# Scaling the rows of x by dinv instead of the rows of the strips, in a normalised-adjacency product with residual and layer norm

**Trace summary.** How to read it: one execution, slowest core, us unless ns; L and a number is a source line. 1 busy time by engine, 2 the same in 40 slices (tenths; PEclk the granted TensorE clock), 3 DMA queues, 4 the chain that set the end, 5 groups by cost and what they waited for, 6 DMA issues and landing times.

```text
span 174.1 us, 2153 instructions
## 1 busy us (share of the span) xinstructions
PE 168.2 (97%) x781; PEld 139.9 (80%) x781; DVE 104.4 (60%) x209; ACT 52.4 (30%) x72; POOL 22.5 (13%) x40
## 2 busy tenths in 40 slices
PE   6999999999999999999999999999999999999990
PEld 6977888888888887777778888888888888888990
DVE  6697997957998639184154537445374453742523
ACT  2134444424344357372171122111221112210002
POOL 1213432422441000000000101011010110101101
PEclk9999999999999999999999999999999999999999
DMA  5999999999964800013011021311213121011011
GB/s 171 398 414 416 412 402 406 412 179 274 412 189 93 269 32 2 0 26 70 0 37 35 0 70 66 109 60 60 97 40 110 60 60 60 13 51 60 0 60 60
DMA packets 9130, 24.75 MB, mean 142 GB/s; under 512 B 1158, under 2 KB 1542, under 8 KB 9120
## 3 DMA queue, kind: packets, MB, share of 16 engines
q1 hardware_dynamic: 8688, 24.01, 40.1%
q10 hardware_dynamic: 432, 0.61, 1.0%
HBM read 20.32 MB, written 2.88 MB: 133 GB/s over the span
## 4 chain that ended last, share of the span: by engine, by line
PE 97%; DVE 1%; POOL 0%; issue 0%; ACT 0%; POOLq 0%; DVEq 0%
PE bank L638 19%; PE bank L637 19%; PE bank L636 19%; PE bank L678 10%; PE bank L682 9%; PE bank L687 9%; PE bank L633 4%; PE bank L643 3%; PE bank L642 3%; ACT xs L439 0%; DVE stats L617 0%; DVE xs L626 0%; POOL ident L310 0%; DVE mv L556 0%; POOL ident L307 0%
## 5 line engine op out<-in xcount | busy, mean ns | idle before, releaser
L638 PE MATMUL bank<-u_hi,w_lo 128*128 128x512 f32 (+1 forms) x96 | 35.6, 371 | 0.0
L637 PE MATMUL bank<-u_lo,w_hi 128*128 128x512 f32 (+1 forms) x96 | 35.6, 371 | 0.0
L636 PE MATMUL bank<-u_hi,w_hi 128*128 128x512 f32 (+1 forms) x96 | 35.6, 371 | 0.0
L407 ACT ACTIVATE w_hi<-AT 128x640 fp32r<-128x640 f32 x22 | 16.2, 739 | 50.7 <-PE bank L643 28.0
L636 PE MATMUL bank<-v_hi,w_hi 128*128 128x512 f32 (+2 forms) x62 | 23.7, 382 | 0.0
L637 PE MATMUL bank<-v_lo,w_hi 128*128 128x512 f32 (+2 forms) x62 | 23.7, 382 | 0.0
L638 PE MATMUL bank<-v_hi,w_lo 128*128 128x512 f32 (+2 forms) x62 | 23.7, 382 | 0.0
L543 DVE TENSOR_TENSOR xs<-bank,xs 128x512 f32<-128x512 f32 x10 | 6.9, 692 | 23.8 <-PE bank L643 23.8
L536 DVE TENSOR_TENSOR w_lo<-AT,w_hi 128x640 fp32r<-128x640 f32 x22 | 17.9, 818 | 5.0 <-ACT w_hi L407 5.0
L636 PEld LDWEIGHTS bank<-u_hi,w_hi 128*128 128x128 f32 x96 | 18.1, 188 | 3.2
L637 PEld LDWEIGHTS bank<-u_lo,w_hi 128*128 128x128 f32 x96 | 18.1, 189 | 3.1
(11 more groups left out here) (65 smaller groups left out, 182.2 us busy)
## 6 DMA issues: line engine op xcount, KB each, us to landing
AT<-in_adjt SPq DMA_DIRECT2D x9, 677.0 KB, 16.7
xs<-in_x SPq DMA_DIRECT2D x21, 256.0 KB, 4.7
ring_early<-in_adj SPq DMA_DIRECT2D x7, 677.0 KB, 17.1
out<-xs SPq DMA_DIRECT2D x11, 256.0 KB, 2.0
ring_own<-in_adj SPq DMA_DIRECT2D x2, 677.0 KB, 12.2
AT<-in_adjt ACTq DMA_DIRECT2D x2, 256.0 KB, 4.4
ring_own<-in_adj SPq DMA_DIRECT2D x2, 256.0 KB, 4.1
t_hi<-t_hi SPq DMA_DIRECT2D x2, 253.9 KB
```

Of the source, the lines that this page charges most:

```text
L407: nc.scalar.activation(at_part(w_hi, i, h), at_source(i, h), ACT.Copy).then_inc(h_hi_done, 1)
L636: nc.tensor.matmul(dst, hi, v_high, start=first, stop=False)
L637: nc.tensor.matmul(dst, hi, v_low, start=False, stop=False)
L638: return nc.tensor.matmul(dst, lo, v_high, start=False, stop=last)
```

**Timings so far.**

| | us |
|---|---|
| time, median of 3 runs (lowest to highest) | 176.2 (176.04 to 176.91) |
| the profiled execution: its time | 176.18 |
| its span, first to last instruction | 174.1 |
| TensorE matmuls busy | 168.2 (97%) |
| VectorE busy | 104.4 (60%) |
| ScalarE busy | 52.4 (30%) |
| GpSimd busy | 22.5 (13%) |

**Reference program.**

```python
# x: 1354 x 512, adj: 1354 x 1354, A = adj, C = adj (all fp32)
S    = (A + A.T) * 0.5 + I
deg  = sum(S, axis=1)
dinv = where(deg > 0, deg ** -0.5, 0)
y    = C @ (dinv[:, None] * S * dinv[None, :]) @ x
out  = layernorm(x + y)            # over the 512 columns, eps 1e-5
```

**Patch.** dinv now scales the rows of x (`v_hi`, `v_lo`), and the words of the strips are split from the unscaled sums. `w_high` waits for the sums, no longer for dinv, and stands before `x_high` on ScalarE; `x_high` waits for dinv, and `x_low` waits for `x_high` as before. For strip 0 the work that had been shared between VectorE and ScalarE on the strip (`w_first`) is shared on x (`x_first`). The strips' high words are made in fewer pieces.

```diff
     def hi_pieces(k):
-        return ((256, SW),) if k == 0 else ((0, 256), (256, SW)) if k < 3 else ((0, SW),)
+        return ((0, 512), (512, SW)) if k == 0 else ((0, SW),)
...
             def x_high(d):
                 k, e = LOADS[d], d % NX
                 p = rows(k)
+
+                c0 = DH if d == 0 else 0
                 act.wait_ge(x_here[e], x_landed(d))
-                nc.scalar.activation(v_hi[:p, k, :], xs[:p, e, :], ACT.Copy).then_inc(x_hi_done, 1)
+                act.wait_ge(dinv_done, d + 1)
+                nc.scalar.activation(v_hi[:p, k, c0:D], xs[:p, e, c0:D], ACT.Copy,
+                                     scale=dinv[:p, k:k + 1]).then_inc(x_hi_done, 1)
 
             def w_high(d):
                 k = LOADS[d]
-                act.wait_ge(dinv_done, d + 1)
...
                 wait_slot1(act, k)
-                for c0, c1 in hi_pieces(k):
-                    nc.scalar.activation(slot1(w_hi, k, c0, c1), ring_strip(d, P, c0, c1), ACT.Copy,
-                                         scale=dinv[:, k:k + 1]).then_inc(w_hi_done, 1)
+                for n, (c0, c1) in enumerate(hi_pieces(k)):
+
+                    act.wait_ge(s_done, s_count(d) - len(chunks(d)) + n + 1)
+                    nc.scalar.activation(slot1(w_hi, k, c0, c1), ring_strip(d, P, c0, c1),
+                                         ACT.Copy).then_inc(w_hi_done, 1)
...
             for d in range(NT):
+                w_high(d)
                 x_high(d)
-                w_high(d)
...
                 dve.wait_ge(x_hi_done, d + 1)
-                nc.vector.tensor_tensor(v_lo[:p, k, :], xs[:p, e, :], words(v_hi[:p, k, :]),
-                                        ALU.subtract).then_inc(x_lo_done, 1)
+                if d == 0:
+                    dve.wait_ge(x_first_done, 1)
+                nc.vector.scalar_tensor_tensor(v_lo[:p, k, :], xs[:p, e, :], dinv[:p, k:k + 1], words(v_hi[:p, k, :]),
+                                               ALU.mult, ALU.subtract).then_inc(x_lo_done, 1)
...
-            def w_first():
+            def x_first():
+                dve.wait_ge(x_here[0], 16)
                 dve.wait_ge(dinv_done, 1)
-                nc.vector.tensor_scalar(slot1(w_hi, 0, 0, 256), ring_strip(0, P, 0, 256), dinv[:, 0:1], None,
-                                        ALU.mult).then_inc(w_first_done, 1)
+                nc.vector.tensor_scalar(v_hi[:, 0, 0:DH], xs[:, 0, 0:DH], dinv[:, 0:1], None,
+                                        ALU.mult).then_inc(x_first_done, 1)
...
                 for c0, c1 in lo_pieces(k):
-                    if k == 0 and c0 == 0:
-                        dve.wait_ge(w_first_done, 1)
-                    else:
-                        dve.wait_ge(w_hi_done, all_of(hi_pieces, k))
-                    nc.vector.scalar_tensor_tensor(slot1(w_lo, k, c0, c1), ring_strip(d, P, c0, c1),
-                                                   dinv[:, k:k + 1], words(slot1(w_hi, k, c0, c1)), ALU.mult,
-                                                   ALU.subtract).then_inc(w_lo_done, 1)
+                    dve.wait_ge(w_hi_done, all_of(hi_pieces, k))
+                    nc.vector.tensor_tensor(slot1(w_lo, k, c0, c1), ring_strip(d, P, c0, c1),
+                                            words(slot1(w_hi, k, c0, c1)), ALU.subtract).then_inc(w_lo_done, 1)
```

More of the change, by code:

```diff
@@ L146, in gcn_residual_layernorm_kernel @@
         x_lo_done = sem("x_lo_done")
-        w_first_done = sem("w_first_done")
+        x_first_done = sem("x_first_done")
         w_hi_done = sem("w_hi_done")
@@ L378, in x_high @@
                 p = rows(k)
+                c0 = DH if d == 0 else 0
                 act.wait_ge(x_here[e], x_landed(d))
-                nc.scalar.activation(v_hi[:p, k, :], xs[:p, e, :], ACT.Copy).then_inc(x_hi_done, 1)
+                act.wait_ge(dinv_done, d + 1)
+                nc.scalar.activation(v_hi[:p, k, c0:D], xs[:p, e, c0:D], ACT.Copy,
+                                     scale=dinv[:p, k:k + 1]).then_inc(x_hi_done, 1)
             def w_high(d):
                 k = LOADS[d]
-                act.wait_ge(dinv_done, d + 1)
                 if k == T:
-                    nc.scalar.activation(t_hi[:TAIL, :N], ring_strip(d, TAIL, 0, N), ACT.Copy,
-                                         scale=dinv[:TAIL, k:k + 1]).then_inc(t_hi_done, 1)
+                    act.wait_ge(s_done, s_count(d))
+                    nc.scalar.activation(t_hi[:TAIL, :N], ring_strip(d, TAIL, 0, N), ACT.Copy).then_inc(t_hi_done, 1)
                     return
                 wait_slot1(act, k)
-                for c0, c1 in hi_pieces(k):
-                    nc.scalar.activation(slot1(w_hi, k, c0, c1), ring_strip(d, P, c0, c1), ACT.Copy,
-                                         scale=dinv[:, k:k + 1]).then_inc(w_hi_done, 1)
+                for n, (c0, c1) in enumerate(hi_pieces(k)):
+                    act.wait_ge(s_done, s_count(d) - len(chunks(d)) + n + 1)
+                    nc.scalar.activation(slot1(w_hi, k, c0, c1), ring_strip(d, P, c0, c1),
+                                         ACT.Copy).then_inc(w_hi_done, 1)
             def w2_high(k):
                 wait_slot2(act, k)
-                nc.scalar.activation(slot2(w_hi, k), S2[:, k, :], ACT.Copy,
-                                     scale=dinv[:, k:k + 1]).then_inc(w2_hi_done, 1)
+                nc.scalar.activation(slot2(w_hi, k), S2[:, k, :], ACT.Copy).then_inc(w2_hi_done, 1)
             def u_high(m):
@@ L504, in w_low @@
                     dve.wait_ge(t_hi_done, 1)
-                    nc.vector.scalar_tensor_tensor(t_lo[:TAIL, :N], ring_strip(d, TAIL, 0, N), dinv[:TAIL, k:k + 1],
-                                                   words(t_hi[:TAIL, :N]), ALU.mult,
-                                                   ALU.subtract).then_inc(t_lo_done, 1)
+                    nc.vector.tensor_tensor(t_lo[:TAIL, :N], ring_strip(d, TAIL, 0, N), words(t_hi[:TAIL, :N]),
+                                            ALU.subtract).then_inc(t_lo_done, 1)
                     return
@@ L521, in w2_low @@
                 dve.wait_ge(w2_hi_done, k + 1)
-                nc.vector.scalar_tensor_tensor(slot2(w_lo, k), S2[:, k, :], dinv[:, k:k + 1],
-                                               words(slot2(w_hi, k)), ALU.mult,
-                                               ALU.subtract).then_inc(w2_lo_done, 1)
+                nc.vector.tensor_tensor(slot2(w_lo, k), S2[:, k, :], words(slot2(w_hi, k)),
+                                        ALU.subtract).then_inc(w2_lo_done, 1)
             def u_low(m):
@@ L573, in _ @@
                 if d == 0:
-                    w_first()
+                    x_first()
                 x_low(d)
@@ L673, in _ @@
                     if k == 0 and m == 0:
-                        pe.wait_ge(w_first_done, 1)
+                        pe.wait_ge(x_first_done, 1)
                     for c0, c1 in hi_pieces(k):
```

**Effect.** Slower: a run takes 0.82% more time than it did.

The kernel became slower by 0.8%: 177.76 us (177.62 to 177.87, 5 runs) against 176.22 us, ratio 1.0082, interval 1.007 to 1.0095. That is 1.5 us more, and above the forecast range. The profiled execution took 177.76 us, with a span of 175.6 us.

What follows compares the result with a forecast made beforehand. TensorE was taken to bound the kernel from its first product, about 9.2 us, to the end. Minus 0.25, plus 0.3, plus 0.25 made about 0.3 us slower: 176.5 us, range 176.0 to 177.2.

Steps and rivals of the forecast that it cites:

- TensorE bounds the kernel: Whole kernel: TensorE bounds from its first product, about 9.2 us, so only that time and its pass 1 waits count.
- The new chain on VectorE: VectorE, each strip: x's low words, formed right after dinv before, now wait first for ScalarE's scaled copy of x.
- The size of the chain: VectorE, each strip: waiting for ScalarE's copy of x, 0.64 us long, costs some 0.67 us more.
- The lag at the outset: Strip 1: x's low words come 0.33 us later and hold TensorE up by about 0.3 us.
- The slack in waiting for loads: VectorE: the growing lag is about absorbed by the strip loaded ninth, whose sums had waited 1.16 us for its transfer.
- Strip 8 loses 0.25 us: TensorE at strip 8: low words come some 1.35 us later, at 56.70 us, costing 0.25 us.
- Both removed waits for pieces: TensorE in pass 1: the strips' high words are ready earlier, which removes two waits and gains 0.2 to 0.3 us.
- The start does not move: First product, strip 0: still needs dinv, then two halves of x scaled side by side; at most 0.05 us change.
- The rival that was named: Ninth load absorbs nothing, strip 8 waits for x and low words: some 1.2 us lost, 177.5 us; clearly slower, chance 0.11.

**Why the prediction was wrong.**

The change made the kernel 1.5 us slower (177.76 against 176.22 us). The main cause: scaling x puts a chain into every round of VectorE, a round being its work for one strip. VectorE forms dinv, waits 0.85 us for ScalarE's copy of x scaled by it, and only then forms x's low words and goes on to the next strip's sums. A round became 4.83 us instead of about 4.0. VectorE no longer caught up while transfers were awaited, and x and the low words of strip 8 reached TensorE late, which lost 0.92 us there; most of the rest, 0.33 us, went at strips 0 and 1, because strip 1's x and low words came late in the same way. With x's dependence on dinv taken out from strip 1 on, all else as changed, the kernel took 176.33 us, so that chain is 1.43 us of the 1.5. With VectorE forming the low words of x one strip later, so that it need not wait, the kernel took 176.75 us and strip 8 lost nothing.

Point by point:

- TensorE bounds the kernel, and only its waits in pass 1 (the first 1024 columns of all strips) and its start count: right. The loss stands complete when the tail's products begin (58.49 us before, 59.96 after), and the spans differ by the same 1.5 us.
- The new chain on VectorE, and strips 1 and 8 as the places where it shows: right in mechanism and place.
- The size of the chain, 0.67 us more a strip: too small, and this is the step that failed. A round grew by 0.81 us: 4.83 less 4.02, the mean of the six rounds of before from strip 2's sums to the tail's, without their waits for transfers. The forecast took ScalarE's copy of x as it stood in the profile before, 0.64 us unscaled; with dinv as a scale operand it takes 0.72. The copy also began 0.10 us after dinv was formed, where the scaled copies of before followed within 0.03 to 0.04. The low words of the strips, now without a scale, gave only some 0.04 us back. The trace of before held the price of the scaled copy: pieces of the strip scaled by dinv took 0.51 us for 256 columns and 0.93 for 768, which puts 512 columns at 0.72. The Trainium skill, page "ScalarE: Activation LUTs", section "What ACT_TABLE_LOAD costs", says that each operand which is a pointer to one value per partition adds about 93 ns to an activation. The traces agree: 0.723 us scaled after the change, and 0.632 unscaled where the copy waited for dinv without scaling by it.
- The lag at the outset, strip 1's low words 0.33 us later: too small as well. They began 0.70 us later (17.73 against 17.03), of which 0.11 stood already at dinv of strip 0.
- The slack in waiting for loads "about absorbs" the lag by the tail's sums: wrong, and it follows from the two sizes. Before, VectorE waited 1.15, 2.04 and 1.16 us for transfers ahead of the sums of strip 5, strip 7 and the tail, 4.35 us in all. The forecast's sizes make 0.33 + 6 x 0.67 = 4.35 us of lag, just as much; the measured ones make 0.71 (strip 2's sums, 15.78 against 15.07) + 6 x 0.81 = 5.57, some 1.2 us too much. The tail's sums began at 43.54 us before and at 44.78 after, 1.24 us later, and two rounds on the lag was 2.66 us. With the wait kept but the copy unscaled, a round was 4.74 us, so 0.72 us more a strip, near the forecast's size. Then the tail's sums began at 43.97, strip 8 lost 0.20 us, and the kernel took 176.86 us, inside the forecast range. So 0.09 us a strip, which the forecast left out, is worth 0.9 us of the time (some 0.1 of that is an earlier start in the profiled execution).
- Strip 8 loses 0.25 us, for its low words only: it lost 0.92. Its x came 0.52 us late (TensorE could have begun at 51.79 + 1.81 = 53.60 and began at 54.12), its low words 0.13 us (58.01 against 56.07 + 1.81 = 57.88), and after each of the two waits the next eight products took 1.95 us instead of 1.81, 0.14 us more each.
- Both removed waits for pieces give back 0.2 to 0.3 us: they gave 0.16. With x's dependence on dinv taken out from strip 1 on, the first product was 0.20 us later than before and the tail only 0.04 later; the difference is what the waits had cost.
- The start does not move, by 0.05 us at most: it moved by 0.23 us. Of that, 0.11 stood already at dinv of strip 0 (8.59 against 8.48 us) and is spread: in the four traces with the new start dinv came between 8.42 and 8.59, though nothing ahead of it differs. The remaining 0.12 is the change's: in these four traces the first product came 0.66 us after dinv was formed, in the one of before 0.54 us after. Before, the first product waited last for VectorE's 256 columns of the strip, x being ready; now it needs both halves of x's columns. The half of x that ScalarE scales takes it 0.51 us, VectorE's half 0.35, so sharing the columns equally leaves the end to ScalarE.
- The rival that was named, a ninth load that absorbs nothing so that strip 8 waits for x and for its low words, with a loss of some 1.2 us and a time of 177.5 us: its outcome is what happened, its reason only in part. Strip 8 waited for both and lost 0.92 us. But the wait for the ninth load, the tail, did absorb its 1.16 us: VectorE came to the tail's sums 2.40 us later than before (44.78 against 42.38, where it had begun to wait), and 1.24 us were left. A chance of 0.11 for slower by over 0.5% left too little margin for a chain whose 0.1 us counts in every round.

What stays open is why the copies of x began 0.10 us after dinv instead of 0.03. The copy that waits for dinv without scaling by it shows the same 0.10 (14.09 to 14.19), so the scale operand is not the reason. VectorE's new first piece of x shows it too. All of these wait for x's transfer first and then for dinv; a second wait alone does not explain it, because the scaled copies of before had one too from strip 3 on, behind that for dinv. No run told this apart.

**What to carry to other kernels.**

When a scale moves from one operand to another, follow which engine now has to wait inside its own loop: work that an engine did right after its own result can turn into a round trip over another engine, and its cost is paid in every round. If that engine was kept on time only by slack in waiting for loads, write down the start of each of its rounds with the longer round and with the arrivals, because a tenth of a microsecond a round can decide whether the slack is enough: here it was worth 0.9 us. Forming such a dependent piece one round later, behind work that needs nothing from the other engine, took 1.0 of the 1.5 us back here.

**What the runs showed of the hardware.**

- A scale operand that holds one value per partition made ScalarE's copy of 512 columns 0.09 us longer (0.723 us in the changed kernel against 0.632 with the same wait and no scale), and that of 1024 columns too (1.15 us scaled in the kernel before, 1.06 unscaled after).
- A wait of TensorE cost more than its idle time: the first block of eight products after a wait took 1.93 to 1.95 us from its start to that of the next block, blocks without a wait 1.81. Five such blocks (the first of strip 0, two of strip 1, two of strip 8) are in the changed kernel.
- A two-input operation of VectorE took nearly the same with and without the scale: 1.23 us unscaled and 1.28 scaled for the low words of 1024 columns. So moving dinv off the strips saved VectorE only some 0.05 us a strip.
